# Context attention in blocks of ten, six times twelve and twice eight key tiles, with minima through TensorE in the last two blocks

**Trace summary.** One profiled execution on the slowest core, in us unless ns is written; L12 is line 12 of the kernel. 1 busy time (PEld: TensorE's weight loads), 2 busy tenths in 40 slices (PEclk: granted clock), 3 DMA queues, 4 the chain that ended last, 5 costly groups with the idle time before them and its releaser, 6 DMA issues.

```text
span 1021.2 us, 36673 instructions
## 1 busy us (share of the span) xinstructions
PE 950.4 (93%) x15617; PEld 684.2 (67%) x15619; DVE 774.8 (76%) x2442; ACT 584.1 (57%) x1556; POOL 202.6 (20%) x129
## 2 busy tenths in 40 slices
PE   2999999999999999999999999999999885588998
PEld 2777776777677667777777777767666653354886
DVE  6455558777887778777888887778799879845995
ACT  4155536665565556656666665666467554513874
POOL 6122102221122111211112211222011000001597
PEclk9899999999999999999999999999999996679999
DMA  8110221012112111301131022111210138350491
GB/s 215 43 44 2 59 60 43 28 34 60 43 44 58 19 43 43 73 5 44 43 75 44 3 55 64 43 41 20 59 44 4 23 96 280 125 187 1 156 354 56
DMA packets 83715, 69.75 MB, mean 68 GB/s; under 512 B 55376, under 2 KB 73696, under 8 KB 79968
## 3 DMA queue, kind: packets, MB, share of 16 engines
q1 hardware_dynamic: 83552, 67.42, 22.4%
HBM read 67.14 MB, written 0.26 MB: 66 GB/s over the span
## 4 chain that ended last, share of the span: by engine, by line
PE 79%; DVE 8%; POOL 5%; issue 3%; ACT 3%; DMA 1%; SPq 1%; POOLq 0%; DVEq 0%; ACTq 0%
PE bank_k L461 14%; PE bank_v L461 14%; PE bank_k L456 12%; PE bank_v L456 12%; PE bank_o L521 9%; PE bank_s L488 8%; POOL expert_lo L917 4%; DVE prob L968 2%; PE bank_s L705 2%; PE bank_t L488 1%; PE bank_a L499 1%; ACT prob L780 1%; DMA raw<-in_ctx_rest 1%; PE bank_t L480 1%; POOL c_lo L893 1%
## 5 line engine op out<-in xcount | busy, mean ns | idle before, releaser
L780 ACT ACTIVATE prob<-prob,neg_max 128x384 f32<-128x384 f32 (+2 forms) x576 | 330.1, 576 | 258.0 <-DVE neg_max L996 258.0
L968 DVE CUSTOM_DVE_ANT_0 prob<-bank_s,mask_sb,neg_max 128x384 f32<-128x384 f32 (+2 forms) x288 | 153.9, 572 | 169.2 <-PE bank_t L488 78.1
L980 DVE STREAM_TRANSPOSE probT<-prob 128x384 f32<-128x384 f32 (+2 forms) x576 | 260.4, 511 | 2.2
L893 POOL TENSOR_TENSOR c_lo<-raw,c_hi 128x512 fp32r<-128x512 f32 (+1 forms) x100 | 128.6, 1289 | 651.4 <-ACT c_hi L744 651.4
L968 DVE CUSTOM_DVE_ANT_0 prob<-bank_t,mask_sb,neg_max 128x384 f32<-128x384 f32 (+2 forms) x288 | 155.6, 579 | 0.0
L488 PE MATMUL bank_s<-k_ring,q_sb 32*32 32x384 f32 (+1 forms) x2048 | 114.6, 494 | 17.5 <-DVE nm_raw L968 17.4
L521 PEld LDWEIGHTS bank_o<-probT,v_ring 128*32 128x32 f32 x6272 | 96.6, 114 | 45.8 <-DVE probT L980 34.5
L488 PE MATMUL bank_t<-k_ring,q_sb 32*32 32x384 f32 (+1 forms) x2048 | 117.4, 494 | 0.0
L521 PE MATMUL bank_o<-probT,v_ring 128*32 128x64 f32 x6272 | 109.1, 226 | 4.1 <-issue 4.1
L780 ACT ACTIVATION_READ_ACCUMULATOR prob<-prob,neg_max 128x1 f32 x576 | 109.2, 190 | 0.0
L456 PE MATMUL bank_k<-c_hi,wk_hi 128*128 128x512 f32 (+1 forms) x200 | 81.8, 409 | 25.1 <-POOL wk_lo L900 17.7
(11 more groups left out here) (233 smaller groups left out, 1465.3 us busy)
## 6 DMA issues: line engine op xcount, KB each, us to landing
raw<-in_ctx_rest SPq DMA_DIRECT2D x24, 1024.0 KB, 5.0
expert<-in_wg SPq DMA_DIRECT2D x16, 512.0 KB, 5.2
expert<-in_wu SPq DMA_DIRECT2D x16, 512.0 KB, 6.3
expert<-in_wd SPq DMA_DIRECT2D x16, 512.0 KB, 7.4
mask_sb<-in_mask SPq DMA_DIRECT2D x112, 48.0 KB, 2.8
wk_nat<-in_wkT SPq DMA_DIRECT2D x1, 1024.0 KB, 8.5
wq_nat<-in_wq SPq DMA_DIRECT2D x4, 256.0 KB, 9.0
wv_nat<-in_wvT SPq DMA_DIRECT2D x1, 1024.0 KB, 12.2
```

The lines of the kernel that those rows point to most:

```text
L780: nc.scalar.activation(held, held, ACT.Exp, bias=neg_max[s % 2][:, n:n + 1], scale=-1.0, accum_out=row_sum[s % 2][:, n:n + 1]).then_inc(pr ...
L893: nc.gpsimd.tensor_tensor(c_lo[c % 2][:, cc, 0:w], raw[c % 2][:, cc, 0:w], c_hi[c % 2][:, cc, 0:w].bitcast(F32), ALU.subtract)\
L968: nc.vector.tensor_tensor_reduce(out=prob[u % PROB_SLOTS][:, r, 0:w], in0=ps_head[r][:, 0:w], in1=mask_sb[:, t, 0:w], scale=-1.0, scalar=n ...
L980: nc.vector.transpose(probT[p % 2][:, r, 0:tiles_of(s), Q * (u % 2):Q * (u % 2 + 1)], prob[u % PROB_SLOTS][:, r, 0:cols_of(s)] .rearrange( ...
```

**Timings so far.**

| what | value |
| --- | --- |
| time, median of 3 runs | 1018.31 us (1017.74 to 1018.56) |
| profiled execution | 1022.92 us, its span 1021.2 us |
| PE, DVE, ACT, POOL busy | 950.4, 774.8, 584.1, 202.6 us |
| 0 to 20 us: PE, DVE busy | 2.3, 10.3 us |
| 400 to 500 us: PE, DVE busy, clock | 99.4, 80.4 us, 1.00 |
| 750 to 800 us: PE, DVE busy | 50.0, 48.7 us |
| 825 to 850 us: PE, DVE busy, clock | 18.5, 21.3 us, 0.86 |
| 875 to 900 us: PE, DVE busy, clock | 15.2, 16.4 us, 0.64 |

**Reference program.**

```python
q = _w8a8_linear(x, wq, bq).reshape(B, N, H, D).transpose(0, 2, 1, 3)
k = (cond @ wk.T + bk).reshape(B, L, H, D).transpose(0, 2, 1, 3)
v = (cond @ wv.T + bv).reshape(B, L, H, D).transpose(0, 2, 1, 3)
scores = jnp.einsum('bhnd,bhld->bhnl', q, k) * inv_sqrt_d + mask[:, None]
attn = jax.nn.softmax(scores, axis=-1)
o = jnp.einsum('bhnl,bhld->bhnd', attn, v)
o = o.transpose(0, 2, 1, 3).reshape(B, N, C)
return _w8a8_linear(o, wo, bo)
...
x = x + _L0_xattn_ref(_layernorm(x), ctx_2048, mask, wq, bq, wk, bk, wv, bv, wo, bo)
x = x + _L0_attn_ref(_layernorm(x), Wq, Wk, Wkg1, Wkg2, bkg2, Wv, Wg, bg, Wo)
x = x + _L0_ffn_ref(_layernorm(x), gate_w, wg, wu, wd)
```

**Modification.** The blocks become 10, six times 12, and twice 8 tiles, again nine. The key ring has 12 pieces in place of 17. The order of the groups is a list: the keys of a block's last chunk come ahead of the rest of the middle one's. Thirteen groups in place of eight stand ahead of the first scores, and the last block has groups until its seventh pair. In the last two blocks a matmul turns a pair's minima onto eight partitions, one reduction combines them, and four small matmuls spread them back. The work on wo moves from the last block to the first. The key weights are loaded and split by groups of heads, two of the low halves on VectorE. The four transposes of a unit become one instruction, or two or three in the late blocks. Context and tail loads are ordered anew.

```diff
-K_PIECES = 17
+K_PIECES = 12
...
-RING = {(0, 0): (0, 1), (0, 1): (2, 1), (0, 2): (4, 1), (0, 3): (6, 1),
-        (1, 0): (0, 1), (1, 1): (8, 1), (1, 2): (11, 1), (1, 3): (3, 1),
-        (2, 0): (0, 1), (2, 1): (6, 3), (2, 2): (7, 3), (2, 3): (8, 3),
-        (3, 0): (0, 1), (3, 1): (4, 1), (3, 2): (3, 4), (3, 3): (12, 1),
-        (4, 0): (0, 1), (4, 1): (8, 2), (4, 2): (9, 2), (4, 3): (4, 1),
-        (5, 0): (0, 1), (5, 1): (7, 2), (5, 2): (3, 5), (5, 3): (10, 2),
-        (6, 0): (0, 1), (6, 1): (5, 1), (6, 2): (4, 4), (6, 3): (9, 2),
-        (7, 0): (0, 1), (7, 1): (3, 1), (7, 2): (10, 2), (7, 3): (6, 1),
-        (8, 0): (0, 1), (8, 1): (2, 1), (8, 2): (4, 1), (8, 3): (9, 1)}
+RING = {(0, 0): (0, 1), (0, 1): (3, 1), (0, 2): (6, 1), (0, 3): (9, 1),
+        (1, 0): (0, 1), (1, 1): (3, 3), (1, 2): (4, 3), (1, 3): (5, 3),
+        (2, 0): (0, 1), (2, 1): (3, 1), (2, 2): (6, 1), (2, 3): (9, 1),
+        (3, 0): (0, 1), (3, 1): (3, 3), (3, 2): (4, 3), (3, 3): (5, 3),
+        (4, 0): (0, 1), (4, 1): (3, 1), (4, 2): (6, 1), (4, 3): (9, 1),
+        (5, 0): (0, 1), (5, 1): (3, 3), (5, 2): (4, 3), (5, 3): (5, 3),
+        (6, 0): (0, 1), (6, 1): (3, 1), (6, 2): (6, 1), (6, 3): (9, 1),
+        (7, 0): (0, 1), (7, 1): (2, 1), (7, 2): (4, 1), (7, 3): (6, 1),
+        (8, 0): (0, 1), (8, 1): (2, 1), (8, 2): (0, 1), (8, 3): (2, 1)}
...
-    return (0, 1) if s == 0 else (23, 24) if s == BLOCKS - 1 else (3 * s - 1, 3 * s, 3 * s + 1)
+    return tuple(range(3 * s, 3 * s + 3)) if s < BLOCKS - 2 else tuple(range(NB - 2 * (BLOCKS - s), NB - 2 * (BLOCKS - s) + 2))
 
 
 def block_of(c):
-    return 0 if c < 2 else min((c + 1) // 3, BLOCKS - 1)
+    return min(c // 3, BLOCKS - 2) if c < NB - 2 else BLOCKS - 1
...
-def groups_before(c):
-    return 0 if c == 0 else 6 + 8 * (c - 1)
-
-
-ALL_GROUPS = groups_before(NB)
-
-
-def part_at(c, m):
-
-    if c in [chunks_of(s)[-1] for s in range(BLOCKS)]:
-        return (0, 1, 4, 5, 6, 7, 2, 3)[m]
-    return m
-
-
-def group(n):
-
-    c, m = (0, n) if n < 6 else ((n - 6) // 8 + 1, (n - 6) % 8)
-    return c, part_at(c, m)
-
-
-def group_of(c, k):
-    return groups_before(c) + [part_at(c, m) for m in range(parts_of(c))].index(k)
+
+
+GROUPS = []
+for _s in range(BLOCKS - 2):
+    _a, _b, _c = chunks_of(_s)
+    GROUPS += [(_a, k) for k in range(parts_of(_a))] + [(_b, k) for k in (0, 1, 4, 5, 6, 7)] + [(_c, k) for k in (0, 1)]\
+        + [(_b, 2), (_b, 3)] + [(_c, k) for k in (4, 5, 6, 7, 2, 3)]
+_a, _b = chunks_of(BLOCKS - 2)
+GROUPS += [(_a, k) for k in range(8)] + [(_b, k) for k in (0, 1, 4, 5, 6, 7, 2, 3)]
+_a, _b = chunks_of(BLOCKS - 1)
+GROUPS += [(_a, k) for k in (0, 1, 4, 5, 6, 7)] + [(_b, k) for k in (0, 1, 4, 5, 6, 7)]\
+    + [(_a, 2), (_b, 2), (_a, 3), (_b, 3)]
+PLACE = {g: n for n, g in enumerate(GROUPS)}
+ALL_GROUPS = len(GROUPS)
+
+
+def first_group(c):
+    return PLACE[(c, 0)]
+
+
+def groups_through(c):
+
+    return max(PLACE[(c, k)] for k in range(parts_of(c))) + 1
+
+
+def groups_for_keys(s, g):
+    return max(PLACE[(c, g)] for c in chunks_of(s)) + 1
+
+
+def groups_for_values(s):
+    return max(PLACE[(c, k)] for c in chunks_of(s) for k in range(G, parts_of(c))) + 1
 
 
 def groups_at(p):
 
     s, q = p // PAIRS, p % PAIRS
-    if s == 0:
-        return 8 + 3 * q
-    if s < BLOCKS - 2:
-        return 32 + 24 * (s - 1) + 3 * q
-    return 176 + 2 * q if s == BLOCKS - 2 else min(ALL_GROUPS, 192 + 3 * q)
+    if s < BLOCKS - 3:
+        return 13 + 24 * s + 3 * q
+    if s == BLOCKS - 3:
+        return 157 + (0, 3, 6, 8, 10, 12, 14, 16)[q]
+    if s == BLOCKS - 2:
+        return 175 + 2 * q
+    return 190 + (0, 2, 4, 5, 6, 7, 8, 8)[q]
...
-    done = 0
-    for b in range(block_of(c)):
-        for q in range(G):
-            if piece_of(c, g) in [piece_of(k, q) for k in chunks_of(b)]:
-                done = UNITS * b + NT * (q + 1)
-    return done
+    return max([UNITS * block_of(k) + NT * (q + 1) for k in range(c + 1) for q in range(G)
+                if PLACE[(k, q)] < PLACE[(c, g)] and piece_of(k, q) == piece_of(c, g)], default=0)
...
+        WO_AT = K_AT + 2 * KiB * K_PIECES + 2 * KiB
+        V_AT = WO_AT + 8 * KiB
...
+        wo_nat = at(V_AT + 36 * KiB, "wo_nat", [P, CC, C])
+        wo_q = at(V_AT + 44 * KiB, "wo_q", [P, CC, C], BF16)
+        woT = at(WO_AT, "woT", [P, CC, C], BF16)
+        wo_scale_w = at(WO_AT + 6 * KiB, "wo_scale_w", [P, CC, P])
+        wo_scale_b = at(WO_AT + 4 * KiB, "wo_scale_b", [P, C])
...
-        WO_STEP = PAIRS * (BLOCKS - 1) + 3
+        WO_STEP = 1
+        LAST = PAIRS * (BLOCKS - 2)
+
+        def maxima(p):
+
+            return (NI - 1) * min(p + 1, LAST) + max(p + 1 - LAST, 0)
...
-                    sp.wait_ge(projected, groups_before(c - 1))
+                    sp.wait_ge(projected, groups_through(c - 2))
...
-            load_ctx(0)
-            sp.dma_start(wk_nat[:, :, :], wkT).then_inc(wk_landed, 16)
-            by_head = wq.rearrange("(d r) c n -> r d c n", r=HG)
-            for r in range(HG):
-                sp.dma_start(wq_nat[D * r:D * (r + 1), :, :], by_head[r]).then_inc(wq_landed, 16)
+            for g in range(G):
+                sp.dma_start(wk_nat[:, :, g * P:(g + 1) * P], wkT[:, :, g * P:(g + 1) * P]).then_inc(wk_landed[g], 16)
+                if g == 0:
+                    load_ctx(0)
...
+            sp.dma_start(wv_nat[:, :, :], wvT).then_inc(wv_landed, 16)
+            by_head = wq.rearrange("(d r) c n -> r d c n", r=HG)
+            for r in range(HG):
+                sp.dma_start(wq_nat[D * r:D * (r + 1), :, :], by_head[r]).then_inc(wq_landed, 16)
             load_ctx(1)
...
+            load_ctx(2)
+            sp.dma_start(wo_nat[:, :, :], wo).then_inc(wo_landed, 16)
+            for s in range(1, BLOCKS):
+                for c in chunks_of(s):
+                    load_ctx(c)
+                for tile in range(NT):
+                    load_mask(s, tile)
...
             for e in range(2):
                 load_expert(e)
+            sp.wait_ge(projected, ALL_GROUPS)
...
+            def gather(p):
+
+                pe.wait_ge(masked, 2 * HEADS * (p + 1))
+                if p % PAIRS == 0:
+                    pe.wait_ge(scaled, 2 * (p // PAIRS))
+                nc.tensor.matmul(bank["a"][0:2 * HEADS, 0:P], nm_raw[p % 2][:, 0, :], ident[:, :],
+                                 start=True, stop=True).then_inc(gathered, 1)
+
+            def spread_min(p):
+                pe.wait_ge(reduced, p - LAST + 1)
+                for i in range(NI):
+                    mm = nc.tensor.matmul(bank["a"][Q * i:Q * (i + 1), 256:256 + 2 * HEADS], nm_min[:, :],
+                                          ident[0:2 * HEADS, 0:2 * HEADS], start=True, stop=True,
+                                          tile_position=(0, Q * i))
+                mm.then_inc(spread, 1)
...
-                    pe.wait_ge(kept, group_of(chunks_of(s)[-1], 7) + 1)
+                    pe.wait_ge(kept, groups_for_values(s))
...
-            pe.wait_ge(w_hi_ready, CC)
+            for n in range(4):
+                pe.wait_ge(w_hi_ready, n + 1)
+                pe.wait_ge(wk_lo_ready[n], 1)
+                project(n, 0)
+                project(n, 1)
+            pe.wait_ge(w_hi_ready, 2 * CC)
             pe.wait_ge(w_lo_ready, CC)
-            for n in range(4):
+            for n in range(4, 6):
                 project(n, 0)
...
+            for n in range(8, groups_at(0)):
+                project(n, 0)
+                project(n, 1)
             pe.wait_ge(q_ready, 1)
 
             for p in range(ALL_PAIRS):
                 todo = range(groups_at(p), groups_at(p + 1) if p + 1 < ALL_PAIRS else ALL_GROUPS)
                 score(2 * p)
+                if p > LAST:
+                    spread_min(p - 1)
                 if p % PAIRS == 0 and p > 0:
                     turn_factor(p // PAIRS - 1)
                 for n in todo[0:1]:
                 score(2 * p + 1)
                 if p >= 2:
                     apply(p - 2)
+                if p >= LAST:
+                    gather(p)
                 if p == WO_STEP + 3:
                     pe.wait_ge(wo_scale_ready, 1)
+                    for k in range(CC):
+                        tr = nc.tensor.transpose(bank["a"][:, k * P:(k + 1) * P], wo_scale_w[:, k, :], ident[:, :])
+                    tr.then_inc(wo_scale_turned, 1)
...
-                c, _ = group(n)
-                m = n - groups_before(c) + (c > 1) - 4
-                if c >= 1 and 0 <= m < 4 and c + 1 < NB:
-                    split(c + 1, m)
+                for c in range(2, NB):
+                    if 0 <= n - first_group(c) + 5 < CC:
+                        split(c, n - first_group(c) + 5)
...
+            keys_high(0)
             for cc in range(CC):
                 split(0, cc)
-            act.wait_ge(wk_landed, 16)
-            for c in range(CC):
-                nc.scalar.activation(wk_hi[:, c, :].rearrange("p (g r d) -> p g r d", g=G, r=HG),
```

(144 more changed lines are left out.)

57 lines of the change are left out of this document (30 added, 27 removed).

**Estimate beforehand.** TensorE was taken to bound the kernel between about 60 and 725 us, VectorE behind that. Late blocks 29, less first-block tiles 10, plus start 4, less slack 7, gave 16 us gained: 1002 us, range 988 to 1018.

**Effect.** Change in run time: +2.8%.

The changed kernel takes 1047.4 us (1043.9 to 1048.5, four runs), the kernel before on the same chip 1018.0 us: a ratio of 1.028, interval 1.026 to 1.031. It is 29 us slower.

A forecast was written before the change was run, and what follows sets the result against it.

The forecast's parts named there:

- Four tiles moved to the first block cost about 10 us: First block: four more tiles cost 8 pairs a third of the 3.3 to 4.4 us for scores and values, about 10 us.
- The seven small minima instructions come off VectorE, so block eight takes 72 us and block nine 61: Last two blocks: last-but-one 72 us in place of 77 at 9.0 a pair, last about 61 in place of 85.
- its case for a slower kernel: Evictions stall TensorE 3 us a block and VectorE waits in every late pair for spread minima: 1026 us; slower 0.13.
- the gain in the late blocks: Last two blocks: shorter last-but-one and last block together save 29 us.
- Block nine shortens: Last block: 8 us of minima and 8 us of weight work leave VectorE, TensorE keeps its clock: 61 us, not 85.
- The start: Before the first block: gains some 4 us, as the first projection no longer waits for all low halves of key weights.
- the missing slack: Block exchanges: first scores need keys projected just before them, so 1 us is charged for each of 7 blocks.

**Why the prediction was wrong.**

The prediction was 1002 us, faster by 16; the kernel takes 1047.4 us, slower by 29. Two causes, about equal, make the outcome: in the first block three small matmuls follow each other on one corner of TensorE's array, and in block eight the minima's way through TensorE makes TensorE wait. With each undone by itself in the changed kernel, it takes 1030.1 us (scores of the first block in two matmuls instead of three per corner) and 1029.8 us (minima of the last two blocks on VectorE); with both undone 1012.3 us, 0.6% faster than the kernel before. Together they cost 35 us.

- **"Four tiles moved to the first block cost about 10 us": this step failed.** It priced tiles at a third of what scores and values take in a later block, where a unit's scores of twelve tiles are one matmul per corner (a 32x32 part of the array). In the first block each chunk is a matmul of its own, and the third chunk makes three in a row on one corner. A unit's scores went from 1.21 to 2.79 us, 25 us over 16 units. With two matmuls a corner for the same ten tiles they took 1.64 us, so 18 of the 25 us are the third matmul and 7 the tiles. The price of the tiles themselves was near: from the first scores to its end the first block takes 93.5 us before, 119.3 us as changed, and 101.2 us in the kernel with both causes undone, 8 us more than before, against the 10. The kernel before, with its six tiles cut into three pieces, slowed from about 1019 to 1041.4 us with no tile added. The changed kernel with its three pieces in another order, so that a corner does not come three times running, took 1031.1 us. So most of it is the succession, not the tiles and not the count. The profile of before could have warned of a price per matmul: 1.21 us for six tiles in two pieces, where twelve tiles in one piece take 0.83 us (439.03 to 439.88 us in its timeline). The jump at the third could not be read from it.
- **"The seven small minima instructions come off VectorE, so block eight takes 72 us and block nine 61": this step failed too; the work came off, the time did not.** Block eight took 90.0 us. VectorE's new steps waited 22.0 us there for a matmul that stands behind a projection group and the next scores, and TensorE waited 7.9 us for the pair's masks ahead of the gathering matmul. The prediction named the first wait in its case for a slower kernel, where it held the late blocks at their old pace, and put it in no term of its sum; block eight came out 5.6 us above its old pace. It missed the second wait, and that is the one that costs, as TensorE bounds the block. With the spreading matmuls moved right behind the gathering one, block eight still took 85.0 us; with no such matmuls, 76.0 us. The seven instructions cost 1.4 us of VectorE's time a pair, the round trip about 1.7 us of TensorE's time even where it stood best.
- **What was left of the gain in the late blocks was sized too high.** The forecast was 133 us for the two blocks and 29 us saved. Without the round trip they take 76.0 and 68.2 us, against 84.4 and 80.1 before: 20 us saved. In block eight TensorE is the limit at 8.2 us a pair, 66 us for eight pairs, and most of the other 10 us lie at the exchange of blocks. There it waits 2.1 us for keys and 2.3 us at the factors, and its clock was at the lower level (1.2 GHz) for 10.2 us after the first of these waits, against 3.4 us at that exchange before; VectorE waits 5.3 us once, until the second unit's scores. For block nine the prediction's own terms, 8 us of minima and 8 us of weight work off 85 us, come to 69 us; the further 8 us down to 61 rested on TensorE keeping its clock and were worked out from no row. It also read the block as 85 us and the one ahead of it as 77, where the trace, cut at the exchanges of blocks, gives 80.1 and 84.4.
- **"Block nine shortens": right in direction, half the size.** 80.1 to 67.6 us, 12.5 in place of 24. The weight work left it, and VectorE was busy 52.7 in place of 68.5 us, as forecast. The granted clock was 0.86 in place of 0.77, a mix of the two levels, with eight projection groups in it instead of six; no run tells apart what the groups and what the missing weight work did.
- **The start and the missing slack were about right.** The first scores stand at 54.8 us with five more projection groups ahead of them, against 44.1 us. Twelve matmuls 0.23 us apart are 2.8 us a group, 13.8 us in all, so the start gained 3 us of the 4 forecast. (Single executions differ: with this start the first scores stood at 50.8 to 54.8 us in six traces, so the gain reads as 3 to 7 us.) TensorE waited 6.7 us in seven waits, 0.8 us at six exchanges and 2.1 us at the one into block eight, for a key group to be kept, against 7 us charged; blocks two to six together took 4.9 us longer.
- **Moving projection groups was no term of the sum.** Five more in the first block cost 13.8 us, while six fewer shortened block seven by 10.5 us and not by 16.6. With the two causes undone, the late blocks save 20.3 us and the start 4.3 us; the tiles cost 7.8, blocks two to six 6.1 and these groups 3.3 us. With 0.3 us saved at the end that leaves the 7.7 us by which its trace is shorter than that of before, where the forecast was 16.

The Trainium skill, "TensorE: Matmul & The Clock Gate", section "Part 3: Packing small matmuls", says that weight loads overlap with running matmuls only where the row group differs. All pieces of a head share a row group in both orders of this case, and going through the column groups first still took a unit from 2.79 to 1.69 us. In the trace of that order the first matmuls of a head on its four corners start 6 to 7 ns apart, each with its own weight load. So the trace does not agree with the row group as the only condition. Whether the weight loads are what holds up three in a row is not shown.

**What to carry to other kernels.**

Before tiles are moved into a block, look at how that block issues them: the same tiles cost 1.64 or 2.79 us a unit by whether two or three matmuls followed each other on one 32x32 corner of the array, and going round the corners cured it (1.69 us) without fewer matmuls. A short task handed to the busiest engine, which works in program order, costs both queues: the waiter stands until the other's queue reaches the task, and that queue stands at the hand-over. Price a round trip by what it makes the engine wait that bounds the stretch: here, 7.9 us of TensorE's waits in block eight. It was even in the last block (67.6 us with it, 68.2 us without), where TensorE was busy 56 of 68 us, and cost 14 us in the one before, where TensorE bounds. Moving one end right behind the other did not help much (85.0 us against 90.0, and 76.0 without it).

**What the runs showed of the hardware.**

Small fp32 matmuls on 32x32 corners leave two records each: 1024 for 512 such matmuls in the first block of the kernel before. They followed at 19 ns a record on the average with two matmuls per corner in a row, at 27 to 29 ns with three in a row, and at 18 ns with three for each corner, but those of the other three corners of the head in between. Widths of 64 or 128 columns made little difference (2.57 us for six tiles, 2.79 us for ten).

The single records show what is lost. At the start of a unit, the first three records on one corner start at 0, 80 and 136 ns, in both traces with three in a row. With two in a row the next corner does not wait for them: the first records of eight corners start 13 to 14 ns apart, all ahead of the first corner's second matmul at 136 ns. With three in a row the next corner's first record comes 142 ns after, so the corners hardly overlap. Why two in a row go through and three do not was not tried.

The Trainium skill, in the section "Wait — 56ns, not 53.3ns?" of the page "TensorE: Matmul & The Clock Gate", says that matmuls do not start closer together than about 25 ns however small they are. Matmuls on different corners start closer here: 13 to 14 ns apart with two in a row, 6 to 7 ns apart within a head when the corners take turns. Over a whole unit, counted by matmul and not by record, the distance is 35 to 38 ns.
